# Heavy scores of two heads side by side in two banks; row statistics, gate steps and memsets moved in a two-layer transformer kernel

## The edit

In the heavy layer a half is now four heads of two 128-row tiles: the lower and the upper 64 rows of a tile follow each other, and write to the two banks of the half. The operands of `weigh` and the columns of the result follow that order, and the normalisation of a half is two VectorE instructions instead of one. In layer 0 the four steps of the row statistics have other places in the turn, and the gates' work, once two steps, is six steps with places of their own, in which TensorE's sum over the rows and the flag come last. At the start of layer 1 GpSimd sets only the column of ones of each `lv`, and sets the constant tiles of `tk` and `tq` after two batches are normalised; ScalarE waits for these constants behind its copies instead of ahead of them.

```diff
--- before.py
+++ after.py
@@ -153,7 +153,7 @@
 
 def l0_batch():
 
-    yield from ((u - 2 * TURN, "norm", n) for n, u in enumerate((12.5, 14.5, 16.5, 17.6)))
+    yield from ((u - 2 * TURN, "norm", n) for n, u in enumerate((6.4, 8.2, 10.2, 14.0)))
     yield 25.3 - 2 * TURN, "turn"
     for n, u in enumerate(PROJECT_AT):
         yield u, "project", n
@@ -185,7 +185,8 @@
     steps = [(MAX_FROM - 1, 0, "later_weights"), (0.5, 0, "later_loads")]
     end = TURN * (B - 1)
     steps += [(end + 15 + 2.5 * k, k, "row_parts") for k in range(B - 1)]
-    steps += [(end + 33, B - 1, "gates"), (end + 35, B - 1, "row_scales")]
+    steps += [(end + u, B - 1, name) for u, name in ((31.5, "gates"), (34, "gate_share"), (35, "gate_rows"), (36.5, "row_scales"),
+                                                     (38, "gate_sum"), (42, "gate_flag"))]
     steps += [(TURN * b + u, b, *step) for b in range(B) for u, *step in l0_batch()]
     return [(name, b, idx) for _, b, name, *idx in sorted(steps, key=lambda step: step[0])]
 
@@ -457,7 +458,7 @@
                     diagonals = ps[:, bank, 0:X * N].rearrange("p (x k) -> p x k", x=X)[:, :, N - P:N]
                     pe.matmul(diagonals, lhsT=g.identb[:], rhs=g.maskb[:, 0:1, :].to_broadcast([P, X, P]),
                               start=False, stop=True).then_inc(scored, 1)
-                elif name == "gates":
+                elif name == "gate_sum":
                     pe.wait_ge(counted, 1)
                     pe.wait_ge(maxed, upto(B, N_MAX, 0))
                     pe.matmul(ps[:, BANKS_MAX[0], 0:1], lhsT=g.ones[:], rhs=total[:], start=True, stop=True).then_inc(summed, 1)
@@ -544,7 +545,7 @@
                     act.wait_ge(h_proj, upto(b, 1, 1))
                     act.wait_ge(squared, upto(b, 1, 0))
                     act.activation(hr[:], ps[:, BANK_M, :], ACT.Relu).then_inc(relu, 1)
-                elif name == "gates":
+                elif name == "gate_share":
                     act.wait_ge(topped, 1)
                     act.activation(d[:, 1, :], d[:, 0, :], ACT.Exp).then_inc(gate_exped, 1)
                 elif name == "minus_max":
@@ -593,6 +594,8 @@
                         ins = dve.max(top[:, t, :], g.logits[:, t, :])
                     link(ins)
                     dve.tensor_tensor(d[:, 0, :], top[:, :, 1], top[:, :, 0], ALU.subtract).then_inc(topped, 1)
+                elif name == "gate_rows":
+                    N = B * T
                     dve.wait_ge(gate_exped, 1)
                     link(dve.tensor_scalar(d[:, 2, :], d[:, 1, :], 1.0, None, ALU.add))
                     link(dve.reciprocal(d[:, 3, :], d[:, 2, :]))
@@ -604,6 +607,7 @@
                 elif name == "row_scales":
                     dve.wait_ge(parts_made, B - 1)
                     row_scales(dve, link, g, slice(0, EARLY))
+                elif name == "gate_flag":
                     dve.wait_ge(summed, 1)
                     dve.tensor_copy(g.any_gate[:], ps[:, BANKS_MAX[0], 0:1]).then_inc(flagged, 1)
                 elif name == "later_weights":
@@ -1026,11 +1030,12 @@
 
         @block.gpsimd
         def _(pool):
+            for a in range(2):
+                pool.memset(lv[a][:, :, :, HDL:HDL + 1], 1.0).then_inc(ones_set, 1)
+            pool.memset(minus[:], -ROOT2).then_inc(ones_set, 1)
+            pool.wait_ge(all_xn, 2)
             pool.memset(tk[:, 0, :, :], 1.0).then_inc(ones_set, 1)
             pool.memset(tq[:, 0, :], 1.0).then_inc(ones_set, 1)
-            for a in range(2):
-                pool.memset(lv[a][:], 1.0).then_inc(ones_set, 1)
-            pool.memset(minus[:], -ROOT2).then_inc(ones_set, 1)
 
         @block.tensor
         def _(pe):
@@ -1205,7 +1210,6 @@
                 order, of, scale, bias = SQUARES[n]
                 act.activation(t(order), t(of), ACT.Square, bias=minus[:] if bias else 0.0, scale=scale).then_inc(squared, 1)
 
-            act.wait_ge(ones_set, 5)
             for b in range(B + 1):
                 if b < B:
                     act.wait_ge(all_turned, b + 1)
@@ -1213,6 +1217,7 @@
                 if b > 0:
                     act.wait_ge(s_proj, b)
                     act.copy(s_rows[b - 1], ps[0:2, 4 + (b - 1) % 4, :]).then_inc(s_out, 1)
+            act.wait_ge(ones_set, 5)
 
             def turn(i, plan, a):
                 nxt = 1 - a
@@ -1637,10 +1642,11 @@
                             pe.wait_ge(q_made, upto(b, 1, 1))
                             pe.wait_ge(k_made, upto(b, 2, 2))
                             pe.wait_ge(oT_made, upto(b, 1, 0))
-                        rows = slice(64 * n, 64 * n + 64)
-                        for c in range(4):
-                            ins = pe.matmul(ps[:, 2 * n + c // 2, (c % 2) * NK:(c % 2 + 1) * NK], lhsT=q[a][rows, c, :],
-                                            rhs=k[a][rows, c, :], start=True, stop=True)
+                        for c in range(2):
+                            for par in range(2):
+                                rows = slice(64 * par, 64 * par + 64)
+                                ins = pe.matmul(ps[:, 2 * n + par, c * NK:(c + 1) * NK], lhsT=q[a][rows, 2 * n + c, :],
+                                                rhs=k[a][rows, 2 * n + c, :], start=True, stop=True)
                         ins.then_inc(scored, 1)
                     elif name == "turned_scores":
                         pe.wait_ge(below_made, upto(b, 2, n + 1))
@@ -1655,10 +1661,11 @@
                             pe.wait_ge(v_made, upto(b, 2, 2))
                         else:
                             pe.wait_ge(y_made, upto(b, 1, 0))
-                        for c in range(4):
+                        for x in range(4):
+                            par, c = divmod(x, 2)
                             for c2 in range(KT):
-                                ins = pe.matmul(ps[:, 4 + n, c * (HDL + 1):(c + 1) * (HDL + 1)],
-                                                lhsT=PT[:, n, c2, c * P:(c + 1) * P], rhs=v[a][:, c2, 2 * c + n, :],
+                                ins = pe.matmul(ps[:, 4 + n, x * (HDL + 1):(x + 1) * (HDL + 1)],
+                                                lhsT=PT[:, n, c2, x * P:(x + 1) * P], rhs=v[a][:, c2, 2 * (2 * n + c) + par, :],
                                                 start=c2 == 0, stop=c2 == KT - 1)
                         ins.then_inc(pv_done, 1)
                     elif name == "turn_out":
@@ -1755,11 +1762,13 @@
                         dve.wait_ge(pv_done, upto(b, 2, n + 1))
                         if n == 0:
                             dve.wait_ge(o_turned, upto(b, 1, 0))
-                        O = ps[:, 4 + n, 0:4 * (HDL + 1)].rearrange("p (c d) -> p c d", c=4)
+                        O = ps[:, 4 + n, 0:4 * (HDL + 1)].rearrange("p (x d) -> p x d", x=4)
                         link(dve.reciprocal(rsum[:, n, :], O[:, :, HDL]))
-                        dve.tensor_tensor(o[:, :, n, :], O[:, :, 0:HDL],
-                                          rsum[:, n, :].rearrange("p (c a) -> p c a", a=1).to_broadcast([P, 4, HDL]),
-                                          ALU.mult).then_inc(o_made, 1)
+                        for par in range(2):
+                            ins = dve.tensor_tensor(o[:, 2 * n:2 * n + 2, par, :], O[:, 2 * par:2 * par + 2, 0:HDL],
+                                                    rsum[:, n, 2 * par:2 * par + 2].rearrange("p (c a) -> p c a", a=1)
+                                                    .to_broadcast([P, 2, HDL]), ALU.mult)
+                        ins.then_inc(o_made, 1)
                     elif name == "scatter":
 
                         dve.wait_ge(scattered, upto(b, 1, 1))
```

## The computation

```
# layer 0: attention and gates
scores = einsum(q, k) / sqrt(8) + alibi_causal_mask ; probs = softmax(scores) ; out = probs @ v
top_vals = top_k(x @ Wr, 2) ; prob = trunc(softmax(top_vals) in the columns of the top two)
# layer 1, heavy: 128 queries and 256 keys chosen of the 512 rows of each batch
q = rmsnorm(xq) @ wq * 64**-0.5        # 8 heads x 128 x 64
k, v = kv of rmsnorm(context)          # 8 heads x 256 x 64, v times the routing scores
attn = softmax(q @ k.T) ; out = (attn @ v) @ wo
```

## Where the time went without the edit

| what | value |
|---|---|
| median of three runs | 1117.1 us (1116.32 to 1118.66) |
| profiled execution, its own time / its span | 1117.4 us / 1115.8 us |
| PE busy / DVE busy / ACT busy / POOL busy | 975.5 / 764.5 / 470.1 / 49.5 us |
| layer 0, 60 to 420 us: PE / DVE busy, granted clock | 335.7 / 278.2 us, 0.97 |
| 436 to 441 us: PE busy, granted clock | 0.20 us, 0.72 |
| start of layer 1, 462.6 to 478 us: PE / DVE / POOL busy, clock | 11.38 / 14.80 / 5.12 us, 0.68 |
| heavy layer, 945 to 1090 us: PE / DVE busy, granted clock | 142.2 / 79.0 us, 0.98 |

### Profiler output for the unedited kernel

How to read it: one execution, slowest core, us unless ns; L and a number is a source line. 1 busy time by engine, 2 the same in 40 slices (tenths; PEclk the granted TensorE clock), 3 DMA queues, 4 the chain that set the end, 5 groups by cost and what they waited for, 6 DMA issues and landing times. The chain is left out here.

```text
span 1115.8 us, 20844 instructions
## 1 busy us (share of the span) xinstructions
PE 975.5 (87%) x7827; PEld 669.3 (60%) x7882; DVE 764.5 (69%) x2123; ACT 470.1 (42%) x829; POOL 49.5 (4%) x60
## 2 busy tenths in 40 slices
PE   4589898989989997688898989898988885999996
PEld 2355555555555653336575757575656575788885
DVE  5787777777777869475756666668878663564643
ACT  2157575656656665363253424252524210232231
POOL 7000101000000000100000000000000000000000
PEclk9899999999999998699999999999999885999996
DMA  5351313222222300000000000000000000000000
GB/s 145 89 130 44 61 35 57 47 44 60 45 46 45 67 11 2 1 3 1 1 1 1 1 1 1 1 4 1 1 1 1 1 1 1 1 20 10 20 11 19
DMA packets 34932, 28.85 MB, mean 26 GB/s; under 512 B 5264, under 2 KB 33648, under 8 KB 34832
## 3 DMA queue, kind: packets, MB, share of 16 engines
q1 hardware_dynamic: 34832, 27.52, 11.1%
HBM read 18.10 MB, written 8.45 MB: 24 GB/s over the span
## 5 line engine op out<-in xcount | busy, mean ns | idle before, releaser
L666 DVE TENSOR_REDUCE l_mx<-ps 128x1 f32<-128x512 f32 (+3 forms) x352 | 214.2, 636 | 65.5 <-PE ps L458 63.3
L557 ACT ACTIVATE l_PT<-ps 128x512 f32<-128x512 f32 x320 | 185.1, 597 | 115.5 <-PE ps L482 114.3
L454 PE MATMUL ps<-l_kS,l_qS 128*128 128x256 bf16 (+3 forms) x489 | 119.7, 303 | 3.0 <-DVE l_mx L666 2.6
L478 PE MATMUL ps<-l_qS,l_kS 128*128 128x128 bf16 (+3 forms) x480 | 112.9, 303 | 2.0 <-DMA l_qS<-l_mT 1.9
L458 PE MATMUL ps<-maskb,identb 128*128 128x128 bf16 (+2 forms) x352 | 87.3, 248 | 7.8 <-DMA l_kS<-by_feature 5.8
L496 PE MATMUL ps<-l_PT,l_va 128*32 128x512 f32 (+3 forms) x1024 | 89.6, 445 | 0.0
L454 PEld LDWEIGHTS ps<-l_kS,l_qS 128*128 128x128 bf16 x512 | 45.8, 99 | 69.5 <-DVE l_mx L666 40.2
L482 PE MATMUL ps<-maskb,identb 128*128 128x256 bf16 (+1 forms) x320 | 82.2, 257 | 2.3 <-issue 0.3
L1167 PEld LDWEIGHTS ps<-l_lv,l_PT 128*128 128x128 f32 x512 | 63.3, 198 | 20.4 <-issue 15.0
L1167 PE MATMUL ps<-l_lv,l_PT 128*128 128x65 f32 x512 | 64.6, 281 | 5.7 <-issue 3.7
L478 PEld LDWEIGHTS ps<-l_qS,l_kS 128*128 128x128 bf16 x512 | 45.4, 102 | 32.7 <-issue 3.5
(11 more groups left out here) (296 smaller groups left out, 1879.1 us busy)
## 6 DMA issues: line engine op xcount, KB each, us to landing
by_feature<-l_part SPq DMA_DIRECT2D x16, 384.0 KB, 2.5
l_qS<-by_feature SPq DMA_DIRECT2D x96, 64.0 KB
l_kS<-by_feature SPq DMA_DIRECT2D x96, 64.0 KB
out_dram<-xs SPq DMA_DIRECT2D x8, 256.0 KB, 2.4
xs<-in_L_attn_x_dram SPq DMA_DIRECT2D x2, 256.0 KB, 2.8
l_PT<-in_L_ffn_wkv_heavy_dram SPq DMA_DIRECT2D x1, 512.0 KB, 4.6
l_qS<-l_mT SPq DMA_DIRECT2D x32, 12.0 KB
w<-in_L_ffn_W_dram SPq DMA_DIRECT2D x2, 256.0 KB, 3.5
```

Source lines behind the costliest of these rows:

```text
L454: pe.matmul(ps[:, bank, x * N:(x + 1) * N], lhsT=q[:, h, qt * P:(qt + 1) * P], rhs=k[:, h, 0:N], start=x == 0, stop=False)
L478: pe.matmul(ps[:, bank, c:c + N], lhsT=kS[a][:, h, kt * P:(kt + 1) * P], rhs=qS[a][:, h, kt * P:S], start=c == 0, stop=False)
L557: act.activation(PT[:, n % PT_SLOTS, :], ps[:, BANK_S + (b * N_EXP + n) % SLOTS, :], ACT.Exp).then_inc(exped, 1)
L666: dve.tensor_reduce(mx[:, grp % 2, qt, heads[0]:heads[-1] + 1], ps[:, BANKS_MAX[(b * N_MAX + n) % 3], 0:len(heads) * (qt + 1) * P].rearran ...
```

## On the chip

Change in run time: -2.9%.

| what | before | after |
|---|---|---|
| median of four runs | 1117.3 us (1116.32 to 1118.66) | 1087.3 us (1079.15 to 1088.97) |
| ratio, 95% interval | | 0.9713 [0.967, 0.9757] |
| profiled execution, its own time / span | 1117.4 / 1115.8 us | 1079.15 / 1077.6 us |

The change made the kernel 2.9% faster: 32 us by the ratio, 27 to 37 by its interval; the medians differ by 30.0 us. A fifth execution of after took 1084.1 us.

What follows compares the result with a forecast made beforehand. Different engines bound the three places; TensorE is the heavy layer's chain almost without a gap, VectorE's chain sets the second layer's start. Terms 7.5 + 9 + 4.5 + 2 = 23 us gave 1094 us, range 1086 to 1105.

Steps and rivals of the forecast that it cites:

- the four parts that were named: Heavy layer's scores 7.5 us, first layer's row statistics 9, gates' sum 4.5, memsets at the second layer's start 2.
- the gain from moving the row statistics: First layer: TensorE waits 15.2 us for split maxima; statistics placed earlier delay single maxima instead; 9 us taken as gained.
- The gates: First layer's end: TensorE idles 4.85 us for the gates' sum; scores now go ahead of it, worth 4.5 us.
- The heavy scores: Heavy layer: 2.90 us of scores fall to about 1.9, 1.0 off each batch, about half in the last; 7.5 in all.
- The ratio taken from the light layer: Light layer's alternating halves and banks take 1.16 us against 0.89 for 8 full-row records: 0.65 of serial time.
- The memsets: Second layer's start: 28 scalings take 10.19 us beside GpSimd's memsets, by four alone 7.84; small memsets gain 2 us.
- Strongest way to end slower: Statistics between maxima cost TensorE 3 us more each batch, paired scores don't overlap: about 1125 us; slower given 0.03.

## Looking back

### Why the prediction was too small: the clock behind the waits was left out

The forecast was 1094 us, 23 us less, in a range of 1086 to 1105. By the ratio, 0.9713, the kernel takes 1085 us, 32 less, just below the range; the median of its runs, 1087.3 us, lies just inside its edge. The kernel got faster, through the four parts that were named, but about half of what the largest part gave has a cause that the forecast left out. Three of four terms were too small and one a little too large, and the missing 8 us lie in the two that were TensorE waits.

- **Main cause: TensorE's waits on VectorE in the first layer went, and with them the half clock behind them.** In the kernel before, TensorE waited 2.48 us in six of the eight batches for the split row maxima, because the row statistics of a later batch stood ahead of them in VectorE's order. In the 4 us behind that wait the granted clock was 0.64, a mix of the two levels (1.2 and 2.4 GHz). After, it stays at 1.00. A steady batch fell from 51.18 us to 48.28; 1.54 us of it is TensorE's own busy time on the same 411 records, 1.36 us idle time. With the new places of the statistics alone a batch took 48.33 us, and the kernel 1104.7 us with a ratio of 0.9873 (0.9838 to 0.9908).
- **The step that failed: the gain from moving the row statistics was put at 9 us, and it measured 14.5.** That is the stage up to the last split maxima; counted from the first transposes of these maxima to the last, it was 16.7 us, and 14.5 us with the statistics moved alone. The 9 us were a share of the 15.2 us of waiting, and as a share of the waiting they were about right: 1.36 us of idle time in each of six batches is an estimated 8 us. The price of the half clock behind each wait, 1.54 us a batch and so an estimated 9 us, was put at nothing. That a part of the wait would come back as waits for single maxima was right: these rose from 1.5 to 7.6 us.
- **The clock by itself** is shown by pairs of batches inside one execution. With one of the four steps moved to just behind the split of the maxima, two batches with idle time of 3.20 and 3.21 us took 51.02 us with the half clock behind the wait and 49.51 us without it. With the statistics where they were before, two neighbouring batches with 3.56 us of idle time each took 51.02 us with it and 49.55 us without it.
- **The gates: forecast 4.5 us, measured 7.1 us in two profiles and 5.2 in a third.** The same omission. In the kernel before TensorE stood still for 4.85 us for the sum of the gates, and then ran at a clock of 0.50 for the 4 us that follow. With the gates' steps alone moved, the stage from the last split maxima to the second layer took 20.26 us instead of 27.37, at a clock of 1.00 instead of 0.74; TensorE's busy time there fell by 3.8 us and its idle time by 3.4, less than the 4.5 that were forecast. In the new kernel with the old memsets, where the same steps stand in the same places, the stage took 22.17 us at a clock of 0.83: the half clock came back before its end.
- **The heavy scores: forecast 1.0 us a batch and 7.5 in all, measured 0.97 and 6.8 to the last batch's scores.** The ratio taken from the light layer, 0.65, was near: 1.93 us for 2.90. All of it came through: with this part alone a batch took 18.06 us instead of 19.03. In the last batch, where half was forecast, the tail was then 25.9 us instead of 26.2. What shortens the scores is that neighbouring matmuls use different halves of the rows: with the two banks in turn but the same 64 rows for all heads of a half, they took 2.90 us as before. The Trainium skill, TensorEngine Tiling (Array Packing), section Key Properties, says that tiles of the array can load weights and multiply in parallel; this trace agrees. In its section Theoretical Speedup the Trainium skill gives up to 2x where the small dimension is at most 64; here two thirds of the time were left, and not half. In its Gotcha 1 the Trainium skill asks for different banks for different row tiles, which the change keeps; a pairing in one bank was not tried.
- **The memsets: forecast 2 us, measured 2.5.** With GpSimd's whole-tile memsets put back into the new kernel, the 28 scalings took 10.19 us instead of 7.64. One scaling lasted 1928 ns there against a median of 344, as long as one memset of 1968 ns. The Trainium skill, SBUF — State Buffer, section Who interferes with whom, says that GpSimd and VectorE share a pair of ports, and that where VectorE's instruction runs in a mode that uses both of its pairs, as a `tensor_scalar` can, one of the two holds the shared pair to its end while the other is blocked; the trace agrees with such a lock rather than with a common slowing.
- **Strongest way to end slower: it did not happen.** It asked for 3 us more TensorE waiting in each batch and for scores that do not overlap. TensorE's idle time in a batch fell by 1.36 us, and the scores overlap. Its 1125 us does not come out of its own terms either: 3 us in six to eight batches, less the 4.5 and 2 us of the gates and the memsets, is 1129 to 1135 us.

The profile of after flatters the change. Its span is 38.2 us below that of before, but 5.0 us of this is the tail behind the last heavy scores, where the clock was 0.89 instead of 0.64. In the runs with one part of the change, and with all but the memsets, the tail took 25.6 to 26.8 us.

### What to carry to other kernels

Price a TensorE wait by its length and by the clock behind it: here a wait of 2.5 us in most batches cost another 1.5 us of slower matmuls, and one of 4.85 us another 3.8. In orders fixed by hand, keep work with slack (statistics for a later batch, flags) away from the short chain that TensorE needs next, and put TensorE's wait for a slow sum behind work that is ready; then look for where the moved work makes new waits. Matmuls over 64 rows gained when neighbours alternated the two halves of the rows and wrote to two banks (1.93 us for 2.90), and a memset beside a VectorE chain that sets the start of a stage is worth moving or shrinking (2.5 us here).

### What the runs showed of the hardware that was not expected

The same wait can be followed by the half clock or not, in one execution of one program: after waits of 1.43 us the next 4 us ran at a granted clock of 0.73 in one batch and 1.00 in another, and in another kernel two neighbouring batches that began with waits of 2.49 and 2.48 us ran at a mean of 1.00 and 0.97. The Trainium skill, TensorE: Matmul & The Clock Gate, Part 1, says that the slow clock is the default and that activity releases it, at a point that varies from run to run; in this trace the clock also varies from batch to batch within one run. It makes single executions differ by several us with no change in the code: the tail behind the last scores took 21.2 us in one profile and 25.6 to 26.8 in others, the stage with the gates' steps in their new places 20.24 and 20.26 us in two profiles and 22.17 in a third, and the main part of the second layer, which the change leaves as it was, 455 to 459 us. A difference of 5 us between two profiles of this kernel is therefore no evidence until the stage that holds it is compared at the same clock.
